# A decoder layer on eight cores: probabilities times values of the second group as high and low fp16 parts

**Profile.** One profiled execution on the slowest core, in us unless ns is written; L12 is line 12 of the kernel. 1 busy time (PEld: TensorE's weight loads), 2 busy tenths in 40 slices (PEclk: granted clock), 3 DMA queues, 4 the chain that ended last, 5 costly groups with the idle time before them and its releaser, 6 DMA issues.

```text
span 222.7 us, 4558 instructions; the slowest of 8 cores (220.1 to 222.7 us)
## 1 busy us (share of the span) xinstructions
PE 185.1 (83%) x1646; PEld 158.5 (71%) x1646; DVE 172.7 (78%) x368; ACT 92.0 (41%) x190; POOL 104.4 (47%) x124
## 2 busy tenths in 40 slices
PE   0299795799899999999999999999998967744542
...
DVE  4786957899898889989888847346987888679581
ACT  2004618304639277546525646026222533523230
POOL 3119685489969898787235350600104123150200
PEclk9999997999999999999999999999999999995555
...
GB/s 162 227 282 65 176 203 111 186 198 203 154 240 71 144 205 140 173 104 146 46 81 4 67 3 1 4 0 32 9 4 0 3 3 0 3 18 0 18 1 37
...
## 3 DMA queue, kind: packets, MB, share of 16 engines
...
## 4 chain that ended last, share of the span: by engine, by line
PE 71%; DVE 14%; DMA 4%; issue 3%; ACT 3%; POOL 2%; ACTq 0%; DVEq 0%; SPq 0%
PE slot L625 14%; PE slot L549 12%; PE slot L721 11%; PE slot L597 3%; PE slot L573 3%; PE slot L607 3%; PE slot L636 3%; DMA rotated_qk<-split 3%; PE slot L602 2%; PE slot L793 2%; PE slot L603 2%; PE slot L577 2%; DVE rope L1310 2%; DMA bqk<-in_bqk 2%; PE slot L809 2%
## 5 line engine op out<-in xcount | busy, mean ns | idle before, releaser
L721 PE MATMUL slot<-xT,wqk 128*128 128x200 f32 x160 | 36.1, 363 | 0.0
L721 PEld LDWEIGHTS slot<-xT,wqk 128*128 128x128 f32 x160 | 28.3, 207 | 2.6 <-issue 0.9
L625 PE MATMUL slot<-V,probs 101*100 101x68 f32 x256 | 25.0, 251 | 0.1
L625 PEld LDWEIGHTS slot<-V,probs 101*100 101x100 f32 x256 | 24.0, 168 | 0.5 <-issue 0.4
L1310 DVE TENSOR_TENSOR rope<-slot,rope_tables 128x800 f32<-128x800 f32 x20 | 19.6, 984 | 4.4 <-PE slot L721 3.7
L924 ACT ACTIVATE split<-rope_sums 128x400 f16<-128x400 f32 x20 | 10.8, 539 | 27.7 <-DMA rotated_qk<-split 15.6
L1035 POOL TENSOR_TENSOR ffn_rows<-ffn_rows 128x512 f32<-128x512 f32 (+2 forms) x8 | 11.2, 1406 | 23.3 <-DVE ffn_rows L1157 23.3
L938 ACT ACTIVATE probs<-slot 101x800 f32<-101x800 f32 x16 | 13.3, 836 | 11.7 <-PE slot L603 11.7
L549 PE MATMUL slot<-wo_hi,attn_outT_hi 128*100 128x256 f16 x64 | 17.4, 273 | 0.0
L549 PE MATMUL slot<-wo_hi,attn_outT_lo 128*100 128x256 f16 x64 | 17.4, 272 | 0.0
L549 PE MATMUL slot<-wo_lo,attn_outT_hi 128*100 128x256 f16 x64 | 17.4, 272 | 0.0
...
## 6 DMA issues: line engine op xcount, KB each, us to landing
...
```

The lines of the kernel that those rows point to most:

```text
L625: ins = pe.matmul(tile(at, *t)[0:T, n // 4, (n % 4) * W:(n % 4) * W + W], PR[kind][0:keys, j % 2, n * T:(n + 1) * T], v, start=True, stop= ...
L721: ins = pe.matmul(out, wqk[:, u, c, col:col + P], xT[1][:, c, :], start=False, stop=(c == CD - 1))
```

**Timings so far.**

| | us |
|---|---|
| median of 3 executions | 224.77 |
| lowest, highest | 223.6, 231.29 |
| profiled execution, its own time | 224.46 |
| its span, slowest core | 222.7 |
| spans of the 8 cores | 220.1 to 222.7 |
| busy PE / weight load / DVE / ACT / POOL | 185.1 / 158.5 / 172.7 / 92.0 / 104.4 |

**Task.**

```python
x = x + attn(layernorm(x))        # qkv with bias, rope, causal mask, a sink logit per head
#   e = exp(logits - m);  w = e / (sum(e) + exp(s - m));  out = (w @ v) @ out_w.T + out_b
x = x + xattn(layernorm(x), ctx)  # 16 heads of width 16, causal, keys and values from ctx
x = x + ffn(layernorm(x))         # silu(g) * u; rows and inputs rounded to fp8 steps
```

**Modification.** For group 1's self attention alone, ScalarE's exp gets a bias of 8 ln 2; ScalarE then copies `probs` to fp16 (the high part), GpSimd subtracts it from `probs` to give the low part, and both do the same once per sequence with `V`. The V unit becomes 3 fp16 products of 65 columns per head in place of one float32 product of 68. The parts lie in the space of the `wqk` weights, which are no longer needed then. The negative maximum takes the sink in as well. All five lists are laid in a new order; the units of group 0, and cross attention, are computed as before.

```diff
+E_SHIFT = 8 * math.log(2.0)
+        free_w = wqk[:].rearrange("p u c n -> p (u c n)").bitcast(F16)
+        PS = free_w[0:TK, 0:32 * T].rearrange("p (i n) -> p i n", i=2)
+        VH = free_w[0:TK, 32 * T:32 * T + 2 * G * NKV * VS].rearrange("p (k b n) -> p k b n", k=2, b=G)
 # TensorE, values()
+                if (g, kind) == (NG - 1, "a"):
+                    pe.wait_ge(v_lo[b], 1)
+                    pe.wait_ge(probs_lo, part_at[at[0], ("S", kind, b, j)])
+                    for n in range(8):
+                        head = 8 * j + n
+                        for x, y in HL:      # (0, 0), (0, 1), (1, 0)
+                            ins = pe.matmul(tile(at, *t)[0:T, n // 4, (n % 4) * W:(n % 4) * W + VS],
+                                            PS[:, j % 2, (8 * x + n) * T:(8 * x + n + 1) * T],
+                                            VH[:, y, b, head // 4 * VS:head // 4 * VS + VS], start=((x, y) == HL[0]), stop=((x, y) == HL[-1]))
+                    ins.then_inc(full_sem(at, *t), 1)
+                    return
 # ScalarE
+                elif what == "vs":
+                    act.activation(VH[:, 0, b, :], V[i][:, b, 0:NKV * VS], ACT.Copy).then_inc(v_hi[b], 1)
 # ScalarE, unit S
+                    if (g, kind) == (NG - 1, "a"):
+                        act.wait_ge(shift_set, 1)
+                        if part_at[at] > 2:
+                            act.wait_ge(probs_lo, part_at[at] - 2)
+                        act.activation(PR[kind][:, j % 2, :]..., tile(at, *unit)[0:keys, :, 0:4 * T],
+                                       ACT.Exp, bias=shift[:], scale=KINDS[kind][1]).then_inc(free_sem(at, *unit), 1)
+                        wait(act, drained(at, *unit))
+                        act.activation(PS[:, j % 2, 0:8 * T], PR[kind][:, j % 2, :], ACT.Copy).then_inc(probs_hi, 1)
 # GpSimd
+                elif what == "vs":
+                    pool.wait_ge(v_hi[b], 1)
+                    pool.tensor_tensor(VH[:, 1, b, :], V[i][:, b, 0:NKV * VS], VH[:, 0, b, :], ALU.subtract).then_inc(v_lo[b], 1)
+                elif what == "S" and (g, unit[1]) == (NG - 1, "a"):
+                    p = unit[3] % 2
+                    pool.wait_ge(probs_hi, part_at[at])
+                    pool.tensor_tensor(PS[:, p, 8 * T:16 * T], PR["a"][:, p, :], PS[:, p, 0:8 * T], ALU.subtract).then_inc(probs_lo, 1)
 # VectorE, unit mT
+                    if (g, kind) == (NG - 1, "a"):
+                        step(dve.tensor_scalar(sink_rest[:], ps[0:NH, 0, 0:T], -1.0, sink_neg[:], ALU.mult, ALU.min))
+                        settled(g)
+                        step(dve.tensor_copy(m[:, 0, :], sink_rest[:]))
+                        settled(g)
+                        dve.tensor_tensor(m[:, 1, :], sink_rest[:], m[:, 0, :], ALU.subtract).then_inc(free_sem(at, *unit), 1)
+                        return
```

A stretch of TensorE's list, before and after:

```diff
-        1.S.a.0.0 1.S.a.0.1 0.mT.c.0.0 1.mT.a.1.0 1.V.a.0.0 1.S.a.0.2 1.xk 1.V.a.0.1 1.S.a.0.3 0.xT.2.1 1.OT.a.0.0
-        0.S.c.0.0 1.V.a.0.2 0.xq.1 1.OT.a.0.1 0.V.c.0.0 1.S.a.1.0 0.S.c.0.1 1.V.a.0.3 1.OT.a.0.2 0.M.c.1.0 0.turn_rows.6
+        1.mT.a.0.0 1.M.a.1.1 0.xv.0 0.xv.1 0.xT.2.0 0.turn_rows.5 0.xq.0 1.ctxT 1.S.a.0.0 0.M.c.0.0 0.M.c.0.1 1.S.a.0.1
+        1.M.a.1.2 0.xT.2.1 1.M.a.1.3 0.mT.c.0.0 1.V.a.0.0 1.S.a.0.2 0.xq.1 1.V.a.0.1 1.OT.a.0.0 0.S.c.0.0 0.S.c.0.1
+        1.mT.a.1.0 1.S.a.0.3 0.V.c.0.0 0.M.c.1.0 0.M.c.1.1 1.V.a.0.2 1.OT.a.0.1 1.S.a.1.0 0.mT.c.1.0 1.V.a.0.3 1.OT.a.0.2
```

The order of the loads changes too; its start, before and after:

```diff
-        0.load 0.wload.0 0.wload.1 0.wload.11 0.later.1 0.indices 0.wload.5 0.wload.2 0.wload.3 0.wload.10
-        0.consts.1 0.wload.4 0.wload.6 0.wload.16 0.consts.2 0.split.0 0.wload.8 0.cload 0.split.1 0.wload.7 1.load
+        0.load 0.wload.0 0.indices 0.consts.2 0.wload.1 1.load 0.consts.1 0.wload.11 0.wload.5 0.wload.2 0.wload.3
+        0.wload.10 0.later.0 0.wload.4 0.split.0 0.wload.6 0.wload.16 0.split.1 0.wload.8 0.split.2 0.wload.7 0.split.3
```

More of the change, by code:

```diff
@@ new lines @@
+        0.wload.9 0.split.4 0.kload 0.split.5 0.split.6 0.qload.0 0.later.1 0.split.7 0.cload 0.qload.1 0.split.8 0.split.9
+        0.qload.2 0.qload.3 1.split.0 0.wload.13 0.wload.14 0.sink 0.wload.12 0.mT.a.0.0 0.wload.17 1.split.1 0.wload.15
+        1.split.2 0.wload.19 0.mT.a.1.0 1.split.3 1.split.4 0.wload.18 0.wload.21 0.wload.22 0.wload.20 1.cload 1.qload.0
+        1.split.5 1.qload.1 1.split.6 1.split.7 1.kload 1.qload.2 1.split.8 1.split.9 1.qload.3 0.mask_rows.6 0.xkload
+        1.mT.a.0.0 0.mT.c.0.0 0.mask_rows.7 1.mT.a.1.0 0.mT.c.1.0 1.xkload 1.mT.c.0.0 1.mT.c.1.0 0.D.0 0.D.1 1.D.0 1.D.1
@@ L89 @@
-        1.S.c.0.1 1.M.c.1.0 1.M.c.1.1 1.V.c.0.1 0.qT.1 1.mT.c.1.0 0.tT.0 0.G.1 0.U.1 1.OT.c.0.0 1.Y.c.0.0 0.D.0 1.S.c.1.0
+        0.bias 0.xT.1 0.qk.0 0.qk.1 0.count.d 0.qk.2 0.count.u 0.qk.3 0.qk.4 0.qk.5 0.v.0 0.v.1 0.qk.6 0.qk.7 0.qk.8 0.qk.9
+        1.xT.1 1.v.0 1.qk.0 1.qk.1 0.M.a.1.0 0.sink 0.M.a.0.0 1.qk.2 0.M.a.0.1 1.qk.3 0.M.a.1.1 0.turn_rows.0 0.M.a.0.2
+        1.v.1 0.M.a.0.3 1.qk.4 0.M.a.1.2 0.mT.a.0.0 0.M.a.1.3 1.qk.5 1.qk.6 0.S.a.0.0 0.S.a.0.1 0.ctxT 0.turn_rows.1
+        0.V.a.0.0 0.S.a.0.2 0.mT.a.1.0 0.V.a.0.1 0.S.a.0.3 0.OT.a.0.0 0.V.a.0.2 1.qk.7 0.S.a.1.0 0.OT.a.0.1 0.V.a.0.3
@@ new lines @@
+        0.turn_rows.2 0.S.a.1.1 0.OT.a.0.2 1.qk.8 0.V.a.1.0 0.OT.a.0.3 0.V.a.1.1 0.S.a.1.2 1.qk.9 0.xk 0.S.a.1.3
+        0.turn_rows.3 0.Y.a.0.0 0.Y.a.0.1 0.Y.a.0.2 0.Y.a.0.3 0.OT.a.1.0 0.V.a.1.2 0.OT.a.1.1 0.V.a.1.3 1.M.a.0.0 1.M.a.1.0
+        0.OT.a.1.2 1.M.a.0.1 0.turn_rows.4 0.OT.a.1.3 1.M.a.0.2 0.Y.a.1.0 0.Y.a.1.1 0.Y.a.1.2 1.M.a.0.3 0.Y.a.1.3
+        1.mT.a.0.0 1.M.a.1.1 0.xv.0 0.xv.1 0.xT.2.0 0.turn_rows.5 0.xq.0 1.ctxT 1.S.a.0.0 0.M.c.0.0 0.M.c.0.1 1.S.a.0.1
+        1.M.a.1.2 0.xT.2.1 1.M.a.1.3 0.mT.c.0.0 1.V.a.0.0 1.S.a.0.2 0.xq.1 1.V.a.0.1 1.OT.a.0.0 0.S.c.0.0 0.S.c.0.1
@@ new lines @@
+        1.mT.a.1.0 1.S.a.0.3 0.V.c.0.0 0.M.c.1.0 0.M.c.1.1 1.V.a.0.2 1.OT.a.0.1 1.S.a.1.0 0.mT.c.1.0 1.V.a.0.3 1.OT.a.0.2
+        1.xk 1.S.a.1.1 0.V.c.0.1 1.OT.a.0.3 0.turn_rows.6 0.S.c.1.0 1.Y.a.0.0 1.V.a.1.0 1.Y.a.0.1 0.OT.c.0.0 1.Y.a.0.2
+        1.Y.a.0.3 1.S.a.1.2 0.turn_rows.7 0.Y.c.0.0 0.S.c.1.1 1.xv.0 1.V.a.1.1 1.xT.2.0 1.S.a.1.3 0.V.c.1.0 1.OT.a.1.0
+        1.V.a.1.2 1.xq.0 1.OT.a.1.1 0.V.c.1.1 1.M.c.0.0 0.qT.0 1.M.c.0.1 0.OT.c.1.0 1.OT.a.1.2 0.U.0 1.V.a.1.3 1.mT.c.0.0
+        0.G.0 0.Y.c.1.0 1.Y.a.1.0 1.OT.a.1.3 1.Y.a.1.1 1.Y.a.1.2 1.S.c.0.0 1.Y.a.1.3 1.V.c.0.0 1.S.c.0.1 1.xT.2.1 1.xq.1
@@ L90 @@
+        1.M.c.1.0 0.qT.1 1.M.c.1.1 1.V.c.0.1 1.mT.c.1.0 0.tT.0 0.G.1 0.U.1 1.OT.c.0.0 1.xv.1 1.Y.c.0.0 1.S.c.1.0 0.D.0
         1.V.c.1.0 1.S.c.1.1 1.V.c.1.1 1.qT.0 1.OT.c.1.0 1.U.0 1.Y.c.1.0 0.tT.1 1.G.0 1.qT.1 1.U.1 0.D.1 1.tT.0 1.G.1 1.D.0
@@ L98 @@
[L98 to L106, removed]
+        0.xT.1 0.split.0 0.count.d 0.count.u 0.split.1 0.split.2 0.split.3 0.scale_rows.0 0.split.4 0.wsplit.16 0.split.5
@@ new lines @@
+        0.split.6 1.xT.1 0.split.7 0.split.8 0.split.9 1.split.0 1.split.1 0.masks.0 0.turn_rows.0 1.split.2 0.wsplit.13
+        0.scale_rows.1 0.masks.1 0.wsplit.14 0.S.a.0.0 0.ctxT 1.split.3 0.wsplit.15 0.S.a.0.1 1.split.4 0.scale_rows.2
+        0.turn_rows.1 0.S.a.0.2 0.wsplit.12 0.wsplit.17 0.OT.a.0.0 1.split.5 0.wsplit.19 0.S.a.0.3 0.S.a.1.0 0.OT.a.0.1
+        0.wsplit.18 0.turn_rows.2 0.wsplit.22 0.OT.a.0.2 1.split.6 0.S.a.1.1 0.scale_rows.3 0.OT.a.0.3 1.split.7
+        0.wsplit.20 0.S.a.1.2 0.xk 0.scale_rows.4 0.wsplit.21 0.turn_rows.3 0.S.a.1.3 1.split.8 0.OT.a.1.0 1.split.9
@@ new lines @@
+        0.OT.a.1.1 0.xzero 0.OT.a.1.2 0.turn_rows.4 0.OT.a.1.3 1.vs.0 0.scale_rows.5 0.xv.0 0.xv.1 0.xT.2.0 0.turn_rows.5
+        1.vs.1 0.xq.0 1.ctxT 1.S.a.0.0 1.S.a.0.1 0.xT.2.1 0.masks.2 1.S.a.0.2 0.xq.1 1.OT.a.0.0 0.S.c.0.0 0.scale_rows.6
+        0.S.c.0.1 1.S.a.0.3 1.OT.a.0.1 1.S.a.1.0 1.OT.a.0.2 1.xk 1.S.a.1.1 1.OT.a.0.3 0.scale_rows.7 0.turn_rows.6
+        0.S.c.1.0 0.OT.c.0.0 0.turn_rows.7 1.S.a.1.2 0.S.c.1.1 1.xv.0 1.xT.2.0 0.y.0 1.OT.a.1.0 1.S.a.1.3 1.xq.0 1.OT.a.1.1
+        0.qT.0 0.OT.c.1.0 1.OT.a.1.2 1.OT.a.1.3 0.h.0 1.S.c.0.0 0.y.1 0.tq.0 1.xT.2.1 1.S.c.0.1 1.xq.1 0.qT.1 0.tT.0
@@ new lines @@
+        1.qk.4 0.round_rows.1 0.mask_rows.2 1.split.3 1.split.4 1.qk.5 0.round_rows.2 1.qk.6 1.split.5 0.mask_rows.3 1.qk.7
+        1.split.6 0.round_rows.3 1.split.7 0.mask_rows.4 1.qk.8 1.qk.9 1.split.8 1.split.9 0.round_rows.4 0.mask_rows.5
+        0.ln.2.0 0.round_rows.5 1.vs.0 0.ln.2.1 1.vs.1 1.S.a.0.0 1.S.a.0.1 0.mask_rows.6 1.S.a.0.2 0.mask_rows.7 1.S.a.0.3
+        0.round_rows.6 1.S.a.1.0 1.S.a.1.1 0.mask_up 0.round_rows.7 1.ln.2.0 0.ln.3.0 1.S.a.1.2 0.y.0 1.S.a.1.3 0.ln.3.1
+        0.h.0 1.ln.2.1 0.y.1 0.tq.0 0.h.1 1.ln.3.0 0.D.0 0.tq.1 1.ln.3.1 0.D.1
@@ L121 @@
[L121 to L125, removed]
@@ L131 @@
[L131 to L134, removed]
+        0.ln.1 0.bias 0.nrm.1 0.onehot 0.qk.0 1.ln.1 0.qk.1 0.count.d 0.count.u 0.qk.2 0.split.1 0.qk.3 0.qk.4 0.split.2
@@ new lines @@
+        0.qk.5 0.v.0 0.split.3 1.nrm.1 0.scale_rows.0 0.v.1 0.qk.6 0.split.4 0.wsplit.16 0.qk.7 0.split.5 0.qk.8 0.split.6
```

(29 more changed lines are left out.)

51 lines of the change are left out of this document (12 added, 39 removed).

**Predicted.** The prediction took TensorE to bound the kernel where the change acts, at 125 to 140 and 155 to 170 us. Eight V units falling from 11.1 to 5.8 to 9.0 us save 3.7 mid-range: 224.8 minus 3.7 gives 221.0 us, range 216.5 to 226.0.

**Effect.**

| | before | changed |
|---|---|---|
| median of 4 executions, us | 228.03 | 235.11 |
| lowest, highest | 223.6, 234.74 | 233.38, 236.57 |
| profiled execution, us | see the page before | 234.77 |
| spans of the eight cores in it, us | 220.1 to 222.7 | 227.3 to 232.7 |
| median of the eight spans | 221.6 | 228.15 |

The account below looks back on a forecast made before the run.

Parts of the forecast that it names:

- the tail behind group 1's self attention: Behind 170 us, a chain of short steps through all engines; TensorE time taken out ahead of it should move it whole.
- the longer way from scores to products: From S to V, about 2.8 us longer per block, mostly hidden by 3 to 7 us of other TensorE work between.
- the relaid loads: In the first 80 us, relaid loads may move the time by a microsecond or two either way.
- the sum: Whole kernel: 224.8 us minus 3.7 saved on TensorE's eight V units gives 221.
- the upper bound: Group 1's V units: 47 ns per fp16 instruction if the weight load sets the price, 1.13 us a unit.
- The strongest slower way of the prediction: Ordered GpSimd subtractions and ScalarE copies delay eight V units, 10 us against 3.7 saved: 231 us; slower by over 2%: 0.10.

**Why the prediction was wrong.**

Main cause of the outcome: the new order of the units, not the fp16 products. With the new lists and the old float32 products the kernel took 233.52 us, 3.3% more than before, out of 4.6% for the whole change; the typical core (the median of the eight cores' spans of one execution) rose from 221.8 to 228.3 us by the order alone. In the new order TensorE stands for VectorE between 60 and 120 us: with the old products it idled 4.9 us there against 0.5 before, with the whole change 6.6 (medians of the eight cores). The chip also granted half the clock for some us, and that is the smaller part: three cores of the kernel with the new order and the old products had none of it between 60 and 175 us and still spanned 225.6 to 228.9 us.

The prediction was 221.0 us, with 216.5 to 226.0 as its range; the changed kernel took 235.11, 4.6% more than before. It had three steps right and four wrong.

- Right: that TensorE bounds the stretches 125 to 140 and 155 to 170 us. It is busy for 15.00 of 15.00 us in both after the change too.
- Right: that the tail behind group 1's self attention moves as a whole. From its last exp to the end it is 66.2 us before and 66.0 after. It moved later, not earlier.
- Right: that the longer way from scores to products is hidden by the new list. In the changed kernel TensorE stands for neither ScalarE's copy (870 ns) nor GpSimd's subtraction (1705 ns, forecast 1.9 us). It was close, though: three of the eight V units on core 7 began only 0.3 to 0.6 us after their low part was there. And the wait is real: with the new products in the old lists TensorE stood 5.7 to 5.9 us for GpSimd on every core, and the typical core was 232.3 us.
- Wrong, and the step that failed most: "the relaid loads may move the first 80 us by a microsecond or two either way". The lists were taken as a cover for the new wait and for nothing else, only their loads got a figure, and the sum took it as nothing. The loads kept to it: TensorE idled 1.4 us less ahead of 60 us. But the order of the units cost 6.5 us on the typical core. With before's order kept up to about 111 us and the old products, that fell to 4.0 us (225.1 against 221.1), so both the early and the late part of the new order have a price. The hint stood in the page before: from 61 to 110 us its slices show TensorE at nines and VectorE at eights and nines. From the first to the last exp of group 0's self attention it took 24.9 us before and 32.3 after. VectorE's own work in this stretch, each instruction at the shortest time that it took in any of these kernels, grew from 20.7 to 25.9 us, and what came on top of that from 3.2 to 6.7 (medians of the eight cores, instructions at the ends counted whole), so that VectorE has no idle time left there.
- Wrong: the turn of group 1's maxima was not in the sum. It grew from two VectorE instructions (0.24 and 0.25 us) to three (0.31, 0.65 and 1.14 us), and TensorE stood 1.69 us behind it. With the maxima as before, the changed kernel's typical core fell from 229.2 to 225.4 us, and from 7.6 to 4.4 us above before of the same chip. The third instruction met GpSimd's new subtraction for `V`; for the second sequence, with GpSimd at rest, it took 0.25 us. This cost depends on the order: in the kernels that keep before's order up to 111 us it was 0.5 us (223.7 against 223.2), as TensorE stood there for the DMA of the maxima instead once the turn was short.
- Wrong in size: a V unit was forecast at 0.72 to 1.13 us and took 1.11, 46 ns for each of 24 products, near the upper bound. The eight units took 8.8 us in place of 11.1, so the change saves 2.3 us on TensorE, at the low end of the forecast 2.1 to 5.3, and not the 3.7 of the sum. The typical core gains 1.9 us by the products (225.1 to 223.2, with before's early order), or 2.1 in the new order (6.5 us above before against 4.4).
- Wrong by omission: a stand of TensorE was priced at its own length. The granted clock was 1.00 from 60 to 140 us before; after the stand at 115 to 117 us it was 0.50 from 120.4 to 124 us, and a product of 400 columns then started every 0.33 us instead of every 0.17. The changed kernel's cores had 0 to 6.8 us of half clock between 60 and 175 us, before's cores none.

The way from before to the change in steps, each kernel taken above before on its own chip: 6.5 us for the new order, then 2.1 off for the products with their copies, then 3.2 for the longer turn, 7.6 in all (229.2 against 221.6). Each step starts where the last one ends, so that they add up is no check of them, and each is good to about 1 us.

The strongest slower way of the prediction, TensorE standing 1.3 us ahead of each V unit, had a time (231 us) nearer the truth and a mechanism that was not there: no such stand occurs in the changed kernel.

One VectorE instruction was drawn out most: the one that makes the low part of the second output weight (`wxo_lo`), 4.03 us against 0.68 before. The Trainium skill, page "SBUF — State Buffer", section "Who interferes with whom", says that a VectorE instruction with two SBUF inputs contends with a GpSimd instruction that reads SBUF, through a shared pair of ports, and one with at most one SBUF input outside certain modes does not. The trace agrees: `wxo_lo`, with two SBUF inputs, took 4.03 us beside a busy GpSimd, and the third instruction of the turn, also with two, 1.14 us beside GpSimd and 0.25 alone. The rope products (983 against 984 ns) and the row maxima (978 against 980 ns), which have at most one input in SBUF, stayed the same. The second instruction of the turn, a copy to bf16 with one input, was drawn out too (0.65 us against 0.20 alone); whether it ran in one of those modes no run shows. But `wxo_lo` is not enough as a cause: with that one instruction moved and back at 0.68 us, the typical core was 229.1 us against 229.2.

What stays open: how much of the early delay is VectorE's drawn-out instructions (19.3 us on top of their shortest times up to group 1's first exp, against 7.8 before, all of them together) and how much is the order itself, as no run had the new early order without them; and what makes up the 4.0 us of the late order. In the kernel with before's early order and the old products TensorE stood 1.2 to 1.5 us for the DMA of the maxima on every core, of 2.2 us of added idle time, with a clock of 0.83 around it on one; no run took this stand away.
